# A bound on the routing gathers of a graph kernel: rows of edges with a target past the last node are not moved

## The edit

Before the run boundaries are found, a new block on VectorE adds 2^20 to the source index of each edge whose target is at or past N = 6250. The 1024 gathers get a bound of NP - 1 = 6399, with which an index past it is no error and its row isn't moved. The three gather buffers are cleared once by VectorE, and no gather starts before all three are cleared.

```diff
+def drop_edges(nc, s, src, dstf, drop, kept):
+    sem = s.sem("dropped")
+    with s.block() as block:
+        @block.vector
+        def _(v):
+            ln = Links(v, sem)
+            ln.mark(v.tensor_scalar(drop[:], dstf[:], float(N), float(1 << 20), ALU.is_ge, ALU.mult))
+            ln.link(v.tensor_copy(kept[:], src[:]))
+            ln.link(v.tensor_tensor(kept[:], kept[:], drop[:], ALU.add))
+            ln.link(v.tensor_copy(src[:], kept[:]))
@@ route_and_hide, GpSimd
-                pool.wait_ge(done, t + 1)
+                pool.wait_ge(done, max(t + 1, 3))
                 for c in range(BC2):
                     col = t * BC2 + c
                     pool.indirect_dma_start(ge[k][:, c, :], None, table,
-                                            bass.IndirectOffsetOnAxis(ap=src[:, col:col + 1], axis=0)).then_inc(got[k], 16)
+                                            bass.IndirectOffsetOnAxis(ap=src[:, col:col + 1], axis=0),
+                                            bounds_check=NP - 1, oob_is_err=False).then_inc(got[k], 16)
@@ route_and_hide, VectorE
             v.sem_inc(out_read, 2)
-            v.sem_inc(done, 3)
+            for k in range(3):
+                v.memset(ge[k][:], 0.0).then_inc(done, 1)
@@ l1_ffn
                 node_stats(nc, g, "st2")
+                drop_edges(nc, s1, src, dstf, keep, reset)
                 boundaries(nc, g, "bnd2", dstf, C2, reset, keep)
                 spread = Spread(nc, g, "ad", GH, dstf, C2, start, end, firsts)
```

## What the kernel has to compute

```python
def _forward(x, edge_index, W_gat, att_src, att_dst, ...):
    # edge_index: (2, 131072), randint(0, 16 * 512); x: 6250 nodes x 256
    h = (x_flat @ W_gat).reshape(M, HEADS, NUM_EXPERTS)         # 4 x 4
    src = jnp.concatenate([edge_index[0], loops])
    dst = jnp.concatenate([edge_index[1], loops])
    a_src = (h * att_src).sum(-1)
    a_dst = (h * att_dst).sum(-1)
    e = jax.nn.leaky_relu(a_src[src] + a_dst[dst], negative_slope=0.2)
    e_max = jax.ops.segment_max(e, dst, num_segments=M)
    ee = jnp.exp(e - e_max[dst])
    denom = jax.ops.segment_sum(ee, dst, num_segments=M)
    alpha = ee / (denom[dst] + 1e-16)
    msg = h[src] * alpha[:, :, None]
    agg = jax.ops.segment_sum(msg, dst, num_segments=M).reshape(M, HEADS * NUM_EXPERTS) + b_gat
    # layer norm, top 2 of 4 experts, softmax over the two: the gates g
    for ei in range(NUM_EXPERTS):
        hh = jax.nn.gelu(x @ W1[ei] + b1[ei], approximate=False)
        out = out + g[..., None] * (hh @ W2[ei] + b2[ei])
```

## The kernel as it stood

| what | before |
|---|---|
| median of 3 | 5287.53 us (5286.79 to 5288.02) |
| profiled execution | 5293.25 us, span 5291.5 us |
| routing gathers (first to last start) | 3755.3 to 5041.2 us of the span |
| busy: PE, DVE, ACT, POOL | 2177.4, 3191.6, 1657.4, 3003.8 us |
| mean DMA rate | 140 GB/s |

### One profiled run, no edit

One profiled execution on the slowest core, in us unless ns is written; L12 is line 12 of the kernel. 1 busy time (PEld: TensorE's weight loads), 2 busy tenths in 40 slices (PEclk: granted clock), 3 DMA queues, 4 the chain that ended last, 5 costly groups with the idle time before them and its releaser, 6 DMA issues. The chain is left out here.

```text
span 5291.5 us, 47558 instructions
## 1 busy us (share of the span) xinstructions
PE 2177.4 (41%) x8512; PEld 1613.0 (30%) x8512; DVE 3191.6 (60%) x9715; ACT 1657.4 (31%) x5447; POOL 3003.8 (57%) x3012
## 2 busy tenths in 40 slices
PE   0400000000613888665555555325466566666200
PEld 0300000000412666334444344214345445555200
DVE  3457777776788677668888888765132222222217
ACT  2123333333100212137777777601122222222000
POOL 3377777775400002357777777543577777777740
PEclk9855555555755999865555555555678778888655
DMA  2378888887102700246666666412222222212115
GB/s 84 60 268 304 303 302 300 300 299 264 54 26 95 294 1 25 66 164 211 223 219 211 222 210 216 150 27 64 35 40 41 38 37 45 37 37 45 32 49 207
DMA packets 248420, 741.30 MB, mean 140 GB/s; under 512 B 85491, under 2 KB 140573, under 8 KB 218557
## 3 DMA queue, kind: packets, MB, share of 16 engines
q1 hardware_dynamic: 111740, 488.51, 25.1%
q0 software_dynamic: 121760, 237.55, 17.1%
q10 hardware_dynamic: 14752, 13.51, 0.8%
HBM read 460.46 MB, written 278.91 MB: 140 GB/s over the span
## 5 line engine op out<-in xcount | busy, mean ns | idle before, releaser
L2073 POOL DMA_INDIRECT x1l_ge<-rtable,x1e_src x1024 | 975.0, 952 | 332.7 <-issue 311.4
L1708 POOL DMA_INDIRECT g1e_kv<-kvtable,g_src x782 | 842.3, 1077 | 244.3 <-issue 235.2
L1017 POOL DMA_INDIRECT g0e_zg<-ztable,g_src x782 | 771.6, 987 | 264.4 <-issue 243.4
L1780 ACT ACTIVATE g1e_kv<-g1e_kv 128x32 f32<-128x32 f32 x3128 | 690.7, 317 | 0.0
L1734 PE MATMUL g1e_pe<-g_wedge,g1e_eat 64*128 64x128 f32 x1564 | 414.7, 439 | 465.8 <-DVE g1e_kv L1817 444.1
L1734 PEld LDWEIGHTS g1e_pe<-g_wedge,g1e_eat 64*128 64x128 f32 x1564 | 350.0, 323 | 550.1 <-issue 541.7
L828 PE MATMUL car_pr<-car_diag,g_ones 128*128 128x128 f32 x24 | 9.5, 501 | 1231.4 <-DVE car_diag L783 1231.4
L2208 PE MATMUL x1l_ph<-x1l_xt,x1r_w 128*128 128x320 f32 x1280 | 383.1, 459 | 230.4 <-ACT x1l_ht L2252 229.9
L1064 DVE SCALAR_TENSOR_TENSOR g0e_ob<-g0e_ob,g0e_wd,g0e_zg 128x256 f32<-128x256 f32 x782 | 380.7, 487 | 70.9 <-ACT g0e_zg L1087 12.3
L828 PEld LDWEIGHTS car_pr<-car_diag,g_ones 128*128 128x128 f32 x24 | 6.0, 310 | 1235.1 <-DVE car_diag L783 1235.1
L2218 PE MATMUL x1l_py<-x1r_w,x1l_ht 128*128 128x256 f32 x1600 | 366.6, 390 | 25.5 <-DVE x1l_yb L2124 25.5
(11 more groups left out here) (431 smaller groups left out, 4926.6 us busy)
## 6 DMA issues: line engine op xcount, KB each, us to landing
gat_sums<-g0e_ob SPq DMA_DIRECT2D x46, 2193.0 KB, 8.3
g0e_ea<-in_edge_attr SPq DMA_DIRECT2D x46, 2176.0 KB, 13.8
msg_sums<-g1e_ob SPq DMA_DIRECT2D x46, 1156.0 KB, 4.6
qfirst<-f_zero SPq DMA_DIRECT2D x46, 1088.0 KB
g1e_qd<-qfirst SPq DMA_DIRECT2D x46, 1088.0 KB, 5.3
expert_outputs<-x1l_yb SPq DMA_DIRECT2D x40, 640.0 KB, 3.0
x1g_y<-expert_outputs SPq DMA_DIRECT2D x10, 2560.0 KB, 9.4
g1e_ea<-in_edge_attr SPq DMA_DIRECT2D x46, 544.0 KB, 6.8
```

Of the source, the lines that this page charges most:

```text
L1017: pool.indirect_dma_start(zg[h][:, k, :], None, ztable, bass.IndirectOffsetOnAxis(ap=g.src[:, col:col + 1], axis=0)).then_inc(z_got[h], 16)
L1708: pool.indirect_dma_start(kv[t % KV][:, k, 0:2 * MSG], None, kvtable, bass.IndirectOffsetOnAxis(ap=g.src[:, col:col + 1], axis=0)).then_in ...
L1780: ins = act.activation(vv, vv, ACT.Copy, scale=kv[t % KV][:, k, 2 * MSG + a:2 * MSG + a + 1])
L2073: pool.indirect_dma_start(ge[k][:, c, :], None, table, bass.IndirectOffsetOnAxis(ap=src[:, col:col + 1], axis=0)).then_inc(got[k], 16)
```

## A guess before measuring

The prediction took GpSimd's issue of the gathers to set the time; 24 us for the bound and 6 us of added work, nothing removed, made +30 us. It forecast 5315 us, range 5291 to 5332 us.

## Measured

Slower: a run takes 1.3% more time than it did.

| what | before | after |
|---|---|---|
| median | 5287.77 us (5286.79 to 5288.99, 4 runs) | 5354.74 us (5350.47 to 5356.89, 4 runs) |
| ratio | | 1.0126, 95% interval 1.0108 to 1.0143 |
| profiled execution, span | 5291.5 us | 5348.1 us |
| first routing gather starts | 3755.3 us | 3739.7 us |
| last routing gather starts | 5041.2 us | 5096.7 us |

What follows compares the result with a forecast made beforehand.

Steps and rivals of the forecast that it cites:

- The pace of the stage: Last layer's routing: GpSimd's issue of 1024 gathers, one every 1.257 us over 1286 us, sets the time, not VectorE or bytes.
- No saving from rows left out: Routing gathers: rows not moved save nothing, as a bounded scatter with all indices out of bounds still took 982 ns.
- 24 ns for the bound: Each routing gather: 982 ns bounded scatter against 944 ns unbounded gather, less 14 ns for direction; 24 us over 1024.
- limits 0 and 38 us: Routing gathers: the least and most that the bound was to add over all 1024, around the expected 24 us.
- The added work: Serial VectorE work: four passes with links and a block boundary about 4.5 us, three clears 1.6 us; together +6 us.

## Afterwards

### Why the prediction missed by more than half

The change gives the routing gathers a bound and an index out of bounds for each edge whose target lies past the last node; the prediction was 5315 us (27 us more), the result 5354.74 us against 5287.77 (67 us more). The prediction's own sum was 24 us for the bound and 6 us for added work; on its 5287.5 us these 30 us make 5317.5 us, not 5315, a slip that matters little here.

**The main cause** is the bound itself. GpSimd issues 1024 gathers one after the other, and each is 53 to 56 ns longer once it has a bound: a median of 997 ns with the bound alone and every row moved, 1000 ns in the changed kernel, 944 ns without. (The 3 ns between 997 and 1000 aren't the bound's: with the added work and no bound the median was 947 ns.) With the bound alone the kernel took 72 us more (63 to 81), as much as with the whole change within the intervals. With the bound and all the rows left out the median was 997 ns too. So the price doesn't depend on how many rows are left out, and nothing is given back for them. A row left out is not skipped either: with all of them left out GpSimd's DMA queue still carried 32,768 packets in the stage, with 4 bytes for each row in place of 80.

**The pace of the stage: right.** The prediction said that GpSimd's issue sets the time, since VectorE waited 459 us for landings, at nearly every step (the trace has such a wait in 23 of the 32). The changed kernel moves 2.4 MB less and takes longer, and VectorE waits 522.7 us. The Trainium skill, "Perfetto Trace Analysis", DMA Instruction — SWDGE (GPSIMD), says that the profiled end of such a DMA is that of descriptor making, not of the data; the trace agrees, with 1.00 us busy and a landing 2.4 us after the issue (medians).

**No saving from rows left out: right.** The prediction read it from 50 bounded scatters in the kernel before, of which the last has all its indices out of bounds and took 982 ns, as much as the median one. It carried this over from scatters to gathers without a row for it, and this time it held: 997 ns with no row left out and with all of them.

**24 ns for the bound: this step failed.** The prediction took a bounded scatter (982 ns) as the model of a bounded gather, subtracted 14 ns that an unbounded scatter took more than an unbounded gather after an idle time, and set the upper limit at 982 - 944 = 38 ns. A bound on single scatters cost 17 to 19 ns (999 to 1002 ns without, 1016 to 1021 with it). So for scatters 24 ns wasn't far off, but by luck: the subtracted 14 ns hang on which unbounded gather is taken. The one chosen took 985 ns; three others of the same trace, each shortly ahead of one of the 999 to 1002 ns scatters, took 953 to 956 ns, and with them the sum would have left nothing for the bound. On gathers it costs three times as much: 944 to 997 ns for 50 gathers in a row, 946 to 999 ns for the median of 782 gathers of 1 KB rows, 953 to 956 up to 1011 to 1022, and 985 to 1045 ns, for single ones. The trace of the kernel before had no bounded gather; "limits 0 and 38 us" was a limit for another instruction. The term was 24 us over 1024 gathers and measured 54 to 57 us.

**Collisions with VectorE: not in the sum.** What the gathers took above their median came to 22.4 us in the changed kernel and 8.3 us before, so this is +14 us of the stage's +71. The prediction's sum had no term for it. A step of VectorE's work holds four products, 0.87 us together, which in most steps begin some 6.5 us after the start of the last gather that they need. At 1.25 us from gather to gather the fifth gather after that one mostly begins 0.2 us before the products and gets by. At 1.30 us apart it begins right with them, ends only 0.87 us after they do and is mostly 1.6 to 1.8 us long. With two small clears on VectorE ahead of the products no gather took over 1.27 us, what lay above the median fell from 22.4 to 4.9 us, and the starts of the 1024 gathers spanned 1336.5 us in place of 1357.0. So the wait comes from VectorE's work in the step. But it is not shown to hang on the timing alone: with the clears, seven gathers that began 0.08 to 0.56 us after the products took 0.99 to 1.11 us, while without them gathers that began 0.1 to 0.6 us after the products took 1.14 to 1.65 us. The Trainium skill, "SBUF — State Buffer", Who interferes with whom, has a VectorE instruction with two SBUF inputs contend with a GpSimd instruction that reads SBUF, through a shared read interface; the products have two, and the waits without the clears fit, but the seven gathers that overlapped the products with the clears and did not wait don't. It also has the one that starts first keep the port; by the records of the changed kernel a gather that started 0.06 us ahead of the products (4211.60 us) took 1.80 us all the same, while one 0.18 us ahead took 1.00 us. What holds the gather stays open.

**The added work: right.** 6 us were forecast for four passes and three clears; the rows after give 3.84 us for the drop block and 1.9 us for the clears, and the kernel with this work and no bound took 10 us more (5 to 15), of which in the profile 5 us lay among the gathers and not ahead of them.

**The sum.** 71 us for the stage and 6 us ahead of it make 77; measured are 67 (57 to 76). In the two profiled executions the gathers of the changed kernel started 15.6 us earlier, in spite of the added work, and the stage's 71 us less 15.6 are the difference of the two spans but for 1 us. The code ahead of the last layer is the same. The 15.6 us come from the middle layer, whose 782 gathers were busy 842.3 us in the profile before and 822.0 in the one after. From the first to the last of their starts were 1079.2 us in the kernel before and 1069.9 with the added work alone, against 1057.0 to 1066.4 us in five kernels that have a bound on gathers elsewhere, none of them on these 782. So the earlier part varies by more than the 10 us missing. With one profile of each kernel it isn't shown whether the bound elsewhere in the program has a part in that; the cause stays open.

### What to carry to other kernels

Where GpSimd's issue of indirect DMAs sets the pace, price the instruction, not its rows: a bound cost each gather in a row 53 to 56 ns here, whether no row, a quarter or all of them were left out. To gain from dropped rows one must issue fewer gathers. Take a price only from the same kind of instruction, since the bound of a scatter was a third as dear; and where one engine's work starts at a fixed delay from another's, look in the timeline for which instruction of the stream the new pace will put on top of it.

### What the runs showed of the hardware that was not expected

- A bound that nothing passes cost a gather of 128 rows 53 to 66 ns on GpSimd and a scatter 17 to 19 ns; with rows of 80 bytes and of 1 KB alike (944 to 997, 946 to 999 ns).
- A row left out of a gather by its bound was still 4 bytes in GpSimd's DMA queue: 32,768 packets with 10.55 MB when every row was moved, as many with 0.59 MB when none was.
- A gather that began about with four products of VectorE of 0.87 us together took up to 1.82 us in place of 1.00; one that began 0.18 to 0.23 us ahead of them lost nothing, though they overlapped for most of its time. With two clears of 0.17 us on VectorE right ahead of the products, gathers that began within them took at most 1.11 us.
- The register MOVE of 29 ns that each bounded DMA brings cost nothing: 311.4 us of issue between the 1024 gathers with it and without.
